# Two-layer graph attention on one core: the last pair's second layer taken batch by batch, the bias products in three pieces, and new orders for the first and last pairs

### What is the reference?

```python
def layer0(x, adj):          # weights (256, 256)
    q, k, v = (x @ W + b for W, b in ((Wq, bq), (Wk, bk), (Wv, bv)))    # 8 heads of 32
    s = einsum('bhnd,bhmd->bhnm', q, k) / sqrt(32)
    p = softmax(where(adj == 0, -inf, s))
    h = einsum('bhnm,bmhd->bnhd', p, v).reshape(b, n, 256) @ Wo + bo
    return layernorm(h + x) * gamma + beta

def layer1(x, adj):
    q, k, v = (x @ W.T + b ...)
    p = softmax(where(adj == 0, -16384.0, einsum('bhnd,bhmd->bhnm', q, k)))
    z = v
    for _ in range(4):                                   # four hops
        z = 0.9 * einsum('bhnm,bhmd->bhnd', p, z) + 0.1 * v
    return layernorm(x + z) * gamma + beta

out = layer1(layer0(x, adj), adj)
```

### What does the change do?

The list of `step` is unchanged, but it now serves steps 7 to 29; what steps 30 and 31 did is written out in `end`, in another order, and the lists of `begin` and `end` are reordered on all five engines. In `begin` the folds are three calls (two rows, then the columns) at separate places, and the rounding and splitting of weights 3 to 6 stand at separate places as well, where four or three of them stood in a row.

The last pair's second layer gets functions of its own. Its probabilities are four halves: two on VectorE, two on GpSimd. Each hop is issued for each batch by itself, in the bank set that held the scores (`psS`); eviction, transpose, addition, statistics and the last scaling are per batch too, with semaphores and small tiles per batch. `statistics` has one more wait, for the aggregation of the pair before. Each batch is stored as it is done, as before. The diff, cut to its core:

```diff
@@ TensorE
-                    pe.wait_ge(pr_s[l][b].sem, pr_s[l][b].at(p))
+                    if l and p.is_(R.number):
+                        pe.wait_ge(pr_b[b][c], 1)
+                    else:
+                        pe.wait_ge(pr_s[l][b].sem, pr_s[l][b].at(p))
...
-            def folds():
+            def last_hop(j, b):
+
+                if j:
+                    pe.wait_ge(hop_s[b], j)
+                else:
+                    pe.wait_ge(v_s[1].sem, v_s[1].at(R))
+                    for saved in pT_s[1][b]:
+                        pe.wait_ge(saved.sem, saved.at(R))
+                src = z[R.parity] if j else v1[R.parity]
+                for c in range(C):
+                    for g in range(G):
+                        h, o = G * c + g, 1024 * b + c * N
+                        last = nc.tensor.matmul(psS[32 * g:32 * g + 32, o:o + N], src[:, b, h * HD:(h + 1) * HD],
+                                                pT1[R.parity][:, b, h, :], start=True, stop=True)
+                last.then_inc(hop_r[b], 1)
+
+            def last_turn(j, b):
+                pe.wait_ge(hopT_s[b], j + 1)
+                for c in range(C):
+                    o = 1024 * b + 512 + c * 128
+                    last = nc.tensor.transpose(psS[:, o:o + 128], hT[R.parity][:, b * C + c, :], ident[:, :])
+                last.then_inc(turn_r[b], 1)
+
+            def fold_row(n, i, dst):
 
                 pe.wait_ge(sc_s, 1)
-                for n, i in ((0, 3), (1, 6)):
-                    pe.wait_ge(w_in[i], 16)
-                    for kc in range(C):
-                        last = nc.tensor.matmul((ps_fold_bo, ps_fold)[n][:, :D], spread_col[:, n, kc, :],
-                                                raw(i)[:, kc, :], start=(kc == 0), stop=(kc == C - 1))
-                    last.then_inc(fold_r, 1)
+                pe.wait_ge(w_in[i], 16)
+                for kc in range(C):
+                    last = nc.tensor.matmul(dst[:, :D], spread_col[:, n, kc, :], raw(i)[:, kc, :],
+                                            start=(kc == 0), stop=(kc == C - 1))
+                last.then_inc(fold_r, 1)
+
+            def fold_columns():
+
...
             def begin():
+                queries(0, 1, Pair(0))
                 queries(0, 0, Pair(0))
-                queries(0, 1, Pair(0))
                 keys(0, 0, Pair(0))
                 keys(0, 1, Pair(0))
                 free((q_s[0], Pair(0)))
+                values(0, 1, Pair(0))
                 values(0, 0, Pair(0))
-                values(0, 1, Pair(0))
                 scores(0, Pair(0))
-                folds()
+                fold_row(0, 3, ps_fold_bo)
+                free((k_s[0], Pair(0)))
+                keys(0, 1, Pair(1))
                 free((v_s[0], Pair(0)))
                 queries(0, 0, Pair(1))
+                fold_row(1, 6, ps_fold)
                 queries(0, 1, Pair(1))
-                free((k_s[0], Pair(0)))
+                fold_columns()
                 keys(0, 0, Pair(1))
-                keys(0, 1, Pair(1))
                 free((q_s[0], Pair(1)))
-                values(0, 0, Pair(1))
                 values(0, 1, Pair(1))
                 pe.wait_ge(fold_s, 3)
                 turn_probs(0, 0, 1, Pair(0))
@@ -501,172 +547,173 @@
                 scores(0, Pair(1))
                 free((pT_s[0][0][1], Pair(0)))
...
+                last_hop(0, 0)
...
+                last_hop(0, 1)
+                last_turn(0, 0)
+                last_turn(0, 1)
+                last_hop(1, 0)
                 free((hT_s[2], Pair(30)))
-                turn_hop(0, Pair(31))
-                free((hT_s[0], Pair(31)))
-                turn_hop(2, Pair(30))
+                hop(3, Pair(30))
+                last_turn(1, 0)
+                last_hop(1, 1)
                 free((z_s[3], Pair(29)))
-                hop(1, Pair(31))
-                free((z_s[0], Pair(31)))
-                hop(3, Pair(30))
-                free((z_s[2], Pair(30)))
-                turn_hop(1, Pair(31))
-                free((hT_s[1], Pair(31)))
                 turn_hop(3, Pair(30))
-                free((hT_s[3], Pair(30)))
-                hop(2, Pair(31))
-                free((z_s[1], Pair(31)))
-                turn_hop(2, Pair(31))
-                free((hT_s[2], Pair(31)))
-                hop(3, Pair(31))
-                free((z_s[3], Pair(30)))
-                turn_hop(3, Pair(31))
+                last_hop(2, 0)
+                last_turn(1, 1)
+                last_turn(2, 0)
+                last_hop(2, 1)
+                last_hop(3, 0)
+                last_turn(2, 1)
+                last_turn(3, 0)
+                last_hop(3, 1)
+                last_turn(3, 1)
...
-            run(step, 7, PAIRS)
+            run(step, 7, 30)
...
@@ ScalarE
+            def last_evict(j, b):
+                act.wait_ge(hop_r[b], j + 1)
+                if j == 0:
+                    act.wait_ge(zr[NUM_HOP - 1].sem, zr[NUM_HOP - 1].at(R - 2))
+                nc.scalar.activation(hT[R.parity][:, b * C:(b + 1) * C, :],
+                                     psS[:, 1024 * b:1024 * b + D].rearrange("p (c n) -> p c n", n=N),
+                                     ACT.Copy, scale=1.0 - ALPHA).then_inc(hopT_s[b], 1)
...
+                last_evict(0, 0)
+                last_evict(0, 1)
+                last_evict(1, 0)
                 save_hop(3, Pair(30))
-                save_hop(2, Pair(31))
-                save_hop(3, Pair(31))
+                last_evict(1, 1)
+                last_evict(2, 0)
+                last_evict(2, 1)
+                last_evict(3, 0)
+                last_evict(3, 1)
...
@@ VectorE: statistics
+                    dve.wait_ge(ag_s[l].sem, ag_s[l].at(p - 1))
...
@@ VectorE
+            def last_reciprocals(b, c):
+
+                dve.wait_ge(exps[1][b].sem, exps[1][b].at(R, LAST_EXP[b][c]))
+                dve.wait_ge(pr_s[1][b].sem, pr_s[1][b].at(R - 1))
+                nc.vector.reciprocal(rec[1][:, b, G * c:G * c + G], tot[1][:, b, G * c:G * c + G]
+                                     ).then_inc(rec_b[b][c], 1)
+
+            def last_probabilities(b, c):
+                dve.wait_ge(rec_b[b][c], 1)
+                for half in tr[1][b]:
+                    dve.wait_ge(half.sem, half.at(R - 1))
+                hs = slice(G * c, G * c + G)
+                nc.vector.tensor_tensor(pr[1][:, b, hs, :], ex[1][:, b, hs, :],
+                                        rec[1][:, b, hs].unsqueeze(2).broadcast_to([128, G, N]), ALU.mult
+                                        ).then_inc(pr_b[b][c], 1)
+
+            def last_add(j, b):
+                dve.wait_ge(turn_r[b], j + 1)
+                if j == NUM_HOP - 1:
+                    dve.wait_ge(zf_s.sem, zf_s.at(R))
+                    for used in on_s:
+                        dve.wait_ge(used.sem, used.at(R - 2))
+                    dst, add = y1[R.parity], zf[R.number % 4]
+                else:
+                    if j == 0:
+                        dve.wait_ge(z0_s.sem, z0_s.at(R))
+                        dve.wait_ge(hr[NUM_HOP - 1].sem, hr[NUM_HOP - 1].at(R - 2))
+                    dst, add = z[R.parity], z0s[R.parity]
+                o = 1024 * b + 512
+                nc.vector.tensor_tensor(dst[:, b, :], psS[:, o:o + D], add[:, b, :], ALU.add).then_inc(hop_s[b], 1)
+
+            def last_statistics(b):
+                dve.wait_ge(hop_s[b], NUM_HOP)
+                nc.vector.bn_stats(bst_b[b][:, :], y1[R.parity][:, b, :]).then_inc(bn_b[b], 1)
+
+            def last_aggregate(b):
+                dve.wait_ge(bn_b[b], 1)
+                nc.vector.bn_aggr(mv_b[b][:, :], bst_b[b][:, :]).then_inc(ag_b[b], 1)
+
+            def last_eps(b):
+                dve.wait_ge(ag_b[b], 1)
+                nc.vector.tensor_scalar(ve_1[b][:, :], mv_b[b][:, 1:2], LN_EPS, None, ALU.add).then_inc(ve_b[b], 1)
+
+            def last_scale(b):
+                dve.wait_ge(ag_b[b], 1)
+                dve.wait_ge(st_s.sem(R), st_s.at(R - 4))
+                nc.vector.scalar_tensor_tensor(out=o_t[R.number % 4][:, b, :], in0=y1[R.parity][:, b, :],
+                                               scalar=mv_b[b][:, 0:1], in1=row[:, GA1, :],
+                                               op0=ALU.subtract, op1=ALU.mult).then_inc(scaled_b[b], 1)
+
+            def last_shift(b):
+                dve.wait_ge(scaled_b[b], 1)
+                dve.wait_ge(rstd_b[b], 1)
+                nc.vector.scalar_tensor_tensor(out=o_t[R.number % 4][:, b, :], in0=o_t[R.number % 4][:, b, :],
+                                               scalar=rstd_1[b][:, 0:1], in1=row[:, BE1, :],
+                                               op0=ALU.mult, op1=ALU.add).then_inc(out_b[b], 1)
...
             def begin():
-                make_mask(Pair(0))
                 save_q(0, Pair(0))
                 save_k(0, Pair(0))
+                make_mask(Pair(0))
+                split_lo(Pair(1))
```

(184 more changed lines are left out.)

1061 lines of the change are left out of this document (633 added, 428 removed).

### Where does the old version spend its time?

How to read it: one execution, slowest core, us unless ns; L and a number is a source line. 1 busy time by engine, 2 the same in 40 slices (tenths; PEclk the granted TensorE clock), 3 DMA queues, 4 the chain that set the end, 5 groups by cost and what they waited for, 6 DMA issues and landing times.

```text
span 778.4 us, 32533 instructions
## 1 busy us (share of the span) xinstructions
PE 751.4 (97%) x11544; PEld 708.3 (91%) x11544; DVE 638.4 (82%) x3093; ACT 665.6 (86%) x2570; POOL 548.7 (70%) x417
## 2 busy tenths in 40 slices
PE   6899999999999999999999999999999999999993
PEld 6788999999999999999999999999999999998973
DVE  5878888888888888888888888888888888888866
ACT  4879998889889888989988988998898998899771
POOL 0436858666777877777777777787777787768884
PEclk9999999999999999999999999999999999999998
DMA  7101011010111100111110111111011111000002
GB/s 240 49 21 51 23 35 37 21 31 23 51 49 51 50 27 26 51 51 49 51 39 27 35 51 50 49 51 30 22 51 50 50 50 37 21 11 30 30 15 68
DMA packets 33245, 34.12 MB, mean 44 GB/s; under 512 B 2368, under 2 KB 28864, under 8 KB 33088
## 3 DMA queue, kind: packets, MB, share of 16 engines
q1 hardware_dynamic: 33088, 32.06, 13.6%
HBM read 23.67 MB, written 8.39 MB: 41 GB/s over the span
## 4 chain that ended last, share of the span: by engine, by line
PE 89%; DVE 3%; ACT 2%; issue 1%; POOLq 0%; POOL 0%; DVEq 0%; ACTq 0%
PE psF L344 23%; PE psF L413 18%; PE psF L353 16%; PE psF L403 15%; PE psS L393 9%; PE psF L458 7%; PE psF L438 2%; ACT ex L1013 2%; DVE sm L1402 1%; DVE bst L1452 0%; DVE w_lo L1345 0%; ACT hT L1047 0%; DVE z L1515 0%; DVE hT L1418 0%; ACT pT L1024 0%
## 5 line engine op out<-in xcount | busy, mean ns | idle before, releaser
L1013 ACT ACTIVATE ex<-sm,nmax 128x128 f32<-128x128 f32 x1024 | 398.1, 397 | 3.3 <-DVE nmax L1402 2.3
L1862 POOL TENSOR_TENSOR pr<-ex,rec 128x1024 f32<-128x1024 f32 x128 | 245.4, 1919 | 99.2 <-DVE rec L1411 99.2
L1402 DVE CUSTOM_DVE_ANT_0 sm<-psS,mask 128x128 f32<-128x128 f32 x1024 | 228.3, 284 | 42.4 <-PE psS L393 42.2
L1013 ACT ACTIVATION_READ_ACCUMULATOR ex<-sm,nmax 128x1 f32 x1024 | 200.9, 196 | 0.0
L1024 ACT ACTIVATE pT<-psF 128x512 f32<-128x512 f32 x256 | 138.9, 597 | 34.4 <-PE psF L403 34.3
L403 PE MATMUL psF<-ident,pr 128*128 128x128 f32 x1024 | 137.8, 276 | 0.8 <-ACT pT L1024 0.5
L403 PEld LDWEIGHTS psF<-ident,pr 128*128 128x128 f32 x1024 | 112.7, 141 | 9.3 <-ACT pT L1024 0.9
L344 PE MATMUL psF<-xh,w_hi 128*128 128x256 f32 x512 | 112.2, 301 | 7.8 <-DVE w_lo L1341 5.8
L344 PE MATMUL psF<-xh,w_lo 128*128 128x256 f32 x512 | 103.9, 285 | 0.0
L344 PE MATMUL psF<-xl,w_hi 128*128 128x256 f32 x512 | 103.4, 284 | 0.0
L413 PE MATMUL psF<-pT,z 128*32 128x128 f32 x3072 | 101.5, 274 | 1.8 <-DVE z L1515 1.8
(11 more groups left out here) (76 smaller groups left out, 1426.2 us busy)
## 6 DMA issues: line engine op xcount, KB each, us to landing
xt_in<-in_x_t SPq DMA_DIRECT2D x32, 256.0 KB, 3.1
x_in<-in_x SPq DMA_DIRECT2D x32, 256.0 KB, 2.9
out<-o_t SPq DMA_DIRECT2D x30, 256.0 KB, 2.2
adj_in<-in_adj SPq DMA_DIRECT2D x32, 128.0 KB, 2.4
pT<-in_w SPq DMA_DIRECT2D x4, 256.0 KB, 4.4
row<-in_rows SPq DMA_DIRECT2D x1, 768.0 KB, 7.1
w_raw<-in_w SPq DMA_DIRECT2D x3, 256.0 KB, 7.6
out<-o_t SPq DMA_DIRECT2D x4, 128.0 KB, 1.8
```

The source lines that it names most:

```text
L1013: e = nc.scalar.activation(ex[l][:, b, h, :], sm[l][:, b, h, :], ACT.Exp, scale=-1.0, bias=nmax[l][:, b, h:h + 1], accum_out=tot[l][:, b, ...
L1402: last = nc.vector.tensor_tensor_reduce(sm[l][:, b, h, :], psS[:, o:o + N], mask[p.parity][:, b, :], -1.0, BIG, ALU.add, ALU.min, nmax[l][ ...
L1862: nc.gpsimd.tensor_tensor(pr[l][:, b, :, :], ex[l][:, b, :, :], rec[l][:, b, :].unsqueeze(2).broadcast_to([128, H, N]), ALU.mult).then_inc ...
```

### What were the times without the change?

| | |
|---|---|
| time, median of 3 runs (lowest to highest) | 779.38 us (779.17 to 780.2) |
| the profiled execution: its own time, its span | 781.37 us, 778.4 us |
| TensorE (PE) busy | 751.4 us, 97% |
| TensorE weight load (PEld) busy | 708.3 us, 91% |
| ScalarE (ACT) busy | 665.6 us, 86% |
| VectorE (DVE) busy | 638.4 us, 82% |
| GpSimd (POOL) busy | 548.7 us, 70% |
| mean granted TensorE clock | 0.994 of full speed |
| share of the chain that ended last on TensorE | 89% |

### What happened to the run time?

Change in run time: -0.55%.

| | before | after |
|---|---|---|
| time, median of 4 runs (lowest to highest) | 779.27 us (779.16 to 780.2) | 775.46 us (775.24 to 775.98) |
| ratio, 95% interval | | 0.9945 (0.9928 to 0.9963) |
| the profiled execution: its own time, its span | 781.37 us, 778.4 us | 775.56 us, 773.7 us |

The change takes 3.81 us off.

What follows compares the result with a forecast made beforehand. The prediction took time as TensorE's work plus its idle time in fill and drain. Fill 2 us plus drain 3.5 us made 5.5 us off 779.4, so 773.9 us, between 769.5 and 778.0.

Steps and rivals of the forecast that it cites:

- The repeating step keeps its list, so only fill and drain count.: Middle of the kernel: TensorE is busy for all of 200 to 400 us, so the change wins or loses only outside it.
- Fill, 2 us: Start: earlier second-pair mask and dealt-out weight-splitting passes recover 2 us of TensorE's 3.6 idle; the first load wait stays.
- The forecast's own row for 20 to 40 us: Profile row of the kernel before, in the fill, cited for TensorE idling 3.6 us.
- Drain, 3.5 us: End: hops by batch about 3.5 us, halved probabilities maybe 1 us, 1 us given back for VectorE's list; 3.5 us saved.
- The hops were given 3.5 us: Last pair: one-batch hops take 2.3 us against 3.38, saving 1.1 in each of four, less 0.7 for second-batch lag.
- The layer norm was to give 1 us back: End: the pair before's finishing passes on VectorE cost 1 us of the gain; layer norm and store cost what they did.
- The halved probabilities were given 1 us: Drain, last pair: halving the probabilities on two engines may add 1 us of gain.
- The other side, a stall of 4 us in the rewritten lists for 782 us,: Last steps: small passes queue on VectorE, a misplaced operation stalls TensorE; drain gains nothing, 4 us lost; slower 0.07.

### Why was the prediction nearly right, and where it was not?

The forecast was 773.9 us, faster by 5.5 us: 2 us from the fill and 3.5 us from the drain. The time is 775.46 us, faster by 3.8 us. The main cause is the drain: **the last pair's second layer taken batch by batch, with its probabilities halved between VectorE and GpSimd, makes the drain 3.26 us shorter** (from the transposes of pair 27's first-layer result on TensorE to the end, 131.80 us before and 128.54 us after). With the last pair's hops and layer norm put back on both batches at once, 2.86 us of that are gone. The fill's new lists bring nothing to the median.

- *The repeating step keeps its list, so only fill and drain count.* Right. A pair takes 22.96 us in the middle of both kernels, with TensorE full, and TensorE's busy time is 751.4 us before and 751.8 us after.
- *Fill, 2 us: a mask of 1.91 us and six splitting passes in a row hold TensorE up.* This is the step that failed. With the fill's new lists alone the kernel took 779.47 us against 779.92 us, ratio 0.9985 (0.9967 to 1.0003). Moving the mask and dealing out the passes alone, the mechanism of the forecast, made it slower: 781.14 us, ratio 1.0025 (1.0007 to 1.0042), part of it, in the traced run, by a second fall of TensorE's clock. The 1.91 us was read as the price of the mask, but the mask is 0.29 us of work; it had started behind a GpSimd pass and ended with it. Passes that are moved meet GpSimd elsewhere: two that take 0.87 us together took 3.22 us there. The trace after shows the same in smaller form, and TensorE's idle time, 0.4 us less in 20 to 40 us, comes back in 40 to 60 us, 1.0 us more.
- *Not in the forecast: TensorE's clock in the fill.* The forecast's own row for 20 to 40 us had a granted clock of 0.96, and it was not used. In 18 of 50 runs of before the mean clock was 0.994 or less, and they took 781.8 us where the others took 779.1 us. In one that was traced, the clock was at its lower level from 18 to 22 us, behind a stretch of waiting and one-column products. With the bias products in pieces none of 30 runs (of three kernels) had such a clock; with the products in a row again, in the kernel after, five of ten had 0.995 or less. (A fourth kernel with the pieces, that with the probabilities whole, loses clock in the drain; one of its ten runs had 0.993, and where was not traced.) That fall cost 1.6 us in the traced run, more than the 1.44 us by which the traces of before and after differ ahead of the drain. The pieces alone on the kernel before still took 779.83 us, since TensorE then waited 1.54 us for VectorE. So the pieces go with a clock that stays up, but why it falls in one run and not in another is open.
- *Drain, 3.5 us.* The sum is nearly right (3.26 us), and that is luck: errors in its terms cancel. The hops were given 3.5 us, at 2.3 us a hop (the forecast's own terms, four times 1.1 less 0.7, make 3.7). Alone, a hop does take 2.18 us, but 2.98 us while the pair before is still at work. With hops and layer norm whole again the last pair's first hop started 0.78 us later and the hops took 1.70 us longer, so the hops are worth 2.5 us. The layer norm was to give 1 us back, and gained 0.38 us in the same comparison. The halved probabilities were given 1 us, and they are done 1.1 us sooner than before; but without the hops by batch they and the new orders bring only 0.4 us.
- *The parts do not add.* With the hops and layer norm whole again the drain is 2.86 us longer. With the probabilities whole it is 4.57 us longer and the kernel took 780.2 us: in the trace TensorE waited 3.1 us for GpSimd, and its clock fell for another 1.3 us. Together that is more than twice what both bring over before. The second is too much, since the new lists put the whole passes later than before had them: they are done 110.68 us after the transposes named above, where before had them done after 108.31 us. Whole probabilities in the old order, with the hops by batch, were not tried, so how much of the 4.57 us belongs to the halving is open.
- *The other side, a stall of 4 us in the rewritten lists for 782 us,* did not come about; the 780.2 us with the probabilities whole shows that such a stall was near.

### What carries over to other kernels?

At the end of a pipelined kernel, where no other work fills a dependent chain, splitting the last item into two independent halves can pay; here it did, with what feeds the chain split too. An instruction's duration on the chain is not its price: look at what ran on the other engines at that time, GpSimd here, and compare the same instruction elsewhere in the trace. Before a difference of 1 us is put down to an order, sort the runs by granted clock, and count from a point behind the first matmuls, whose speed differs from run to run.

### What was unexpected of the hardware?

- The clock in the fill differs from run to run of the same program. Before had 18 of 50 runs at 0.990 to 0.994 and 32 at 0.996 to 0.998; its medians differ by 2.7 us.
- The same instruction of VectorE, a mask of 128x256, took 0.28 to 1.99 us in one trace; the long one ended 0.16 us after a GpSimd pass that had started before it.
- A wait of TensorE of 2.0 us in the drain, after one of 1.1 us, was followed by a granted clock of 0.74 and then 0.50 over the next two stretches of 2 us, which cost 1.3 us on top.
- At the very start the first 13 pairs of matmuls before and the first 10 after take 0.43 us each (7 to 13 in the traces of this case) and later ones 0.24 us, though the column of the granted clock stands at 1.00 there: in that stretch the matmuls' own times show the level, and the column does not.
